# Eight of the 64 state-space units moved ahead of the loop, with an early list of work on four engines

**Profiler page.** The page is one execution under the profiler, slowest core; times in us unless marked ns, Lnnn a source line. Parts: engine busy times, 40 slices in busy tenths (PEclk is TensorE's granted clock), DMA queues, the critical chain, the costliest instruction groups (busy, mean ns, idle before and its releaser), DMA issues.

```text
span 404.3 us, 3888 instructions
## 1 busy us (share of the span) xinstructions
PE 333.3 (82%) x1156; PEld 170.9 (42%) x1156; DVE 339.5 (84%) x514; ACT 229.5 (57%) x353; POOL 253.3 (63%) x185
## 2 busy tenths in 40 slices
PE   0799699999999888668657786678878888699987
PEld 0345457867647532123222342233424434335366
DVE  6699976585674686399999999989999999999673
ACT  2799559755762398845353453558535476445521
POOL 4553751632012300269999997999989999899610
PEclk9999899999999999559999998999999999999999
DMA  8200000000000000413333332233333153323001
GB/s 261 100 1 0 0 2 1 2 1 2 0 8 1 0 0 14 163 61 103 96 104 105 116 116 81 78 101 99 114 104 92 69 152 106 116 54 113 1 2 53
DMA packets 17575, 26.18 MB, mean 65 GB/s; under 512 B 1801, under 2 KB 6418, under 8 KB 17554
## 3 DMA queue, kind: packets, MB, share of 16 engines
q1 hardware_dynamic: 16210, 24.79, 20.0%
q10 hardware_dynamic: 1344, 1.14, 0.9%
HBM read 24.61 MB, written 1.31 MB: 64 GB/s over the span
## 4 chain that ended last, share of the span: by engine, by line
PE 35%; DVE 27%; issue 13%; ACT 11%; POOL 10%; DMA 2%; ACTq 0%; POOLq 0%; DVEq 0%
DVE SCR L1154 14%; DVE SCR L1142 7%; PE PS L309 7%; PE PS L316 7%; ACT PS L854 4%; POOL SCR L1350 4%; POOL XI L1350 2%; DMA ffn_int<-in_ffn_dram 2%; PE PS L405 2%; PE PS L530 2%; POOL SCR L1365 2%; PE PS L400 2%; PE PS L363 1%; PE PS L364 1%; PE PS L436 1%
## 5 line engine op out<-in xcount | busy, mean ns | idle before, releaser
L1154 DVE TENSOR_TENSOR_SCAN SCR<-PS,SCR 128x1024 f32<-128x1024 f32 x64 | 144.9, 2280 | 1.2 <-POOL SCR L1365 1.2
L854 ACT ACTIVATE PS<-DT,nega 128x511 f32<-128x511 f32 x128 | 83.1, 681 | 92.7 <-DVE SCR L1154 92.4
L1350 POOL TENSOR_TENSOR SCR<-SCR,PP 128x1024 f32<-128x1024 f32 x43 | 101.4, 2368 | 11.1 <-DVE SCR L1154 11.1
L530 PE MATMUL PS<-SCR,eye 128*128 128x512 f32 x176 | 85.1, 608 | 7.9 <-POOL SCR L1350 7.8
L1142 DVE TENSOR_TENSOR SCR<-DU,PS 128x1024 f32<-128x1024 f32 x48 | 57.5, 1199 | 1.3 <-PE PS L517 1.3
L1365 POOL TENSOR_TENSOR SCR<-DU,XI 128x512 f32<-128x512 f32 x32 | 41.0, 1281 | 25.6 <-DMA XI<-bc_rows 25.6
L530 PEld LDWEIGHTS PS<-SCR,eye 128*128 128x128 f32 x176 | 33.2, 194 | 41.3 <-issue 26.2
L1350 POOL TENSOR_TENSOR XI<-SCR,PP 128x1024 f32<-128x1024 f32 x20 | 47.5, 2383 | 2.5 <-DVE SCR L1154 2.5
L517 PE MATMUL PS<-H,sel 128*128 128x512 bf16 x48 | 19.8, 413 | 32.0 <-DVE SCR L1142 30.5
L1269 POOL TENSOR_SCALAR rstd<-moments 128x4 f32<-128x4 f32 x19 | 4.3, 224 | 58.4 <-DVE moments L930 57.5
L530 PE MATMUL PS<-XI,eye 128*128 128x512 f32 x80 | 39.6, 619 | 1.2 <-POOL XI L1350 1.2
(11 more groups left out here) (169 smaller groups left out, 585.0 us busy)
## 6 DMA issues: line engine op xcount, KB each, us to landing
PP<-bc_rows SPq DMA_DIRECT2D x64, 256.0 KB, 3.2
XI<-bc_rows SPq DMA_DIRECT2D x16, 256.0 KB, 3.3
out_dram<-X SPq DMA_DIRECT2D x3, 256.0 KB, 3.7
ffn_int<-in_ffn_dram ACTq DMA_DIRECT2D x1, 576.0 KB, 8.5
X<-in_x_dram SPq DMA_DIRECT2D x2, 256.0 KB, 3.7
X<-in_x_dram ACTq DMA_DIRECT2D x2, 256.0 KB, 6.0
sel<-in_sel_dram SPq DMA_DIRECT2D x1, 512.0 KB
att<-in_att_dram SPq DMA_DIRECT2D x1, 256.0 KB, 6.6
```

Of the source, the lines that this page charges most:

```text
L530: last = mm(bank_y[:, h, :], ident, term_ring[n % TERMS][:, h, :], start=False, stop=(n % NS == NS - 1), skip_group_check=True)
L854: last = activation(decay_ring[n % 2][:, h, 1:T], DT[g][:, h, 1:T], ACT.Exp, scale=nega[:, NS * h + s:NS * h + s + 1])
L1154: ve.tensor_tensor_scan(flat(state_ring[r]), flat(decay_ring[r % 2]), flat(drive_ring[r]), 0.0, ALU.mult, ALU.add).then_inc(scanned, 1)
L1350: gp.tensor_tensor(term_ring[n % TERMS], state_ring[r], c_ring[r].unsqueeze(1).to_broadcast([P, DH, T]), ALU.mult).then_inc(weighed, 1)
```

**Timings so far.**

| | us |
|---|---|
| median of 3 runs (405.4 to 405.6) | 405.44 |
| profiled execution, its own time | 406.12 |
| its span in the trace | 404.3 |
| busy: PE, DVE, ACT, POOL | 333.3, 339.5, 229.5, 253.3 |
| start of DU of sequence 0 (L1100) | 119.60 |
| start of the first drive product of the loop (L1142) | 169.23 |
| start of the first scan of the loop (L1154) | 172.30 |
| mean of one half of a decay tile (L854, two per unit) | 0.681 |
| mean of one remainder of the stack (L1092, L1096; DVE, two per sequence) | 0.695, 0.688 |
| mean of one copy of the projection for the convolution (L772, ACT, one per sequence) | 1.023 |
| mean of one of L798, L802, L794, L789 (ACT, one each per sequence) | 0.590, 0.626, 0.588, 0.583 |
| mean of one pass of the spread of B in bfloat16 (L517, PE) | 0.413 |

**Computes.**

```python
xz = xn @ in_proj_w
xi, z = jnp.split(xz, 2, axis=-1)
xc = jax.nn.silu(causal_conv4(xi) + conv_b)        # four taps along the sequence
dbc = xc @ x_proj_w
dt = jax.nn.softplus(dbc[..., :8] @ dt_proj_w + dt_proj_b)
Bm, Cm = dbc[..., 8:24], dbc[..., 24:]             # 16 states
A = -jnp.exp(A_log)
def step(h, inp):
    u_t, dt_t, b_t, c_t = inp
    h = jnp.exp(dt_t[..., None] * A) * h + (dt_t * u_t)[..., None] * b_t[:, None, :]
    return h, jnp.einsum('bds,bs->bd', h, c_t)
y = ys + xc * D_skip
out = (y * jax.nn.silu(z)) @ out_proj_w
```

**Change tried.** Units 0 to 7 (half of sequence 0) leave the loop, which begins with unit 8. Their decay (ACT), drive product (POOL, all eight rows by DMA), scan (DVE) and product with C (POOL) are steps of the front's lists. The first six products stay in six tiles that are free at that time, and POOL adds the last two products to two of these; PE sums the six tiles at the start of the loop. The decays share one PSUM tile, and drives and states have two buffers each.

The convolution reads the projection in PSUM, not a copy in SBUF. The gate projection now comes ahead of the input projection. The row of B is spread by a float32 matmul whose weights are a broadcast column of the identity, in place of one bfloat16 matmul on a stack of three bfloat16 parts, so that the stack and its remainders go; the rows for B, C and the low-rank part are taken in one activation. The lists of PE, ACT, DVE and POOL have a new order. Several semaphores of DVE become one.

```diff
+EARLY = 8
+ACCS = 6
+EARLY_ORDER = (4, 5, 3, 0, 1, 2)
+early_drive, early_state = [tiles(0, 0), tiles(0, 2)], [tiles(0, 4), tiles(0, 6)]
+early_decay_pair, early_sum = PS[0], [DU[q][:] for q in range(1, B)] + [XI[q][:, :, 0:T] for q in range(1, B)]
 # PE
-mm(bank_b, sel[:, s, :], ST[g], start=True, stop=True).then_inc(b_spread, 1)
+mm(bank_b, eye[32:32 + NS, 32 + s:33 + s].to_broadcast([NS, P]), B_ROWS[g], start=True, stop=True).then_inc(b_spread, 1)
+            def early_total(k):
+                if k + ACCS < EARLY:
+                    pe.wait_ge(added_early, k + 1)
+                else:
+                    pe.wait_ge(weighed, k + 1)
+                for h in range(DH):
+                    last = mm(bank_y[:, h, :], ident, early_sum[k][:, h, :], start=False, stop=False, skip_group_check=True)
+                last.then_inc(y_summed, 1)
-            for n in range(NS * B):
+            for n in range(EARLY, NS * B):
...
 # ACT
+            def early_decay(n):
+                act.wait_ge(scalars_set, 3)
+                act.wait_ge(dt_made, 1)
+                act.wait_ge(zeros_early, 1)
+                if n >= 1:
+                    act.wait_ge(scanned, n)
+                for h in range(DH):
+                    last = activation(early_decay_pair[:, h, 1:T], DT[0][:, h, 1:T], ACT.Exp,
+                                      scale=nega[:, NS * h + n:NS * h + n + 1])
+                last.then_inc(decayed, 1)
             def begin_conv(q):
                 act.wait_ge(xi_out, q + 1)
-                activation(XI[q][:, :, 3:T + 3], PS[q][:], ACT.Copy)
-            def take_low(q):
-            def take_bc(q):
-            def take_stack(q):
-            def second_part(q):
+            def take_rows(q):
+                activation(U[q][0:32 + 2 * NS], PA[q][0:32 + 2 * NS], ACT.Identity,
+                           bias=eye[0:32 + 2 * NS, RANK:RANK + 1]).then_inc(rows_taken, 1)
 # end of ACT's list, new
+                    (conv_silu, 0), (silu1, 1), (silu0, 2), (take_rows, 0), (silu2, 1), (softplus, 0),
+                    (third_norm, 3), (early_decay, 0), (silu1, 2), (silu0, 3), (silu2, 2), (early_decay, 1),
+                    (silu1, 3), (skip_weights, 3), (early_decay, 2), (silu2, 3), (early_decay, 3), (fourth_norm, 1),
+                    (early_decay, 4), (keep_gate, 1), (fourth_norm, 2), (begin_conv, 1), (keep_gate, 2),
+                    (early_decay, 5), (fourth_norm, 3), (begin_conv, 2), (conv_silu, 1), (keep_gate, 3),
+                    (early_decay, 6), (begin_conv, 3), (take_rows, 1), (early_decay, 7), (conv_silu, 2),
+                    (conv_silu, 3), (take_rows, 2), (softplus, 1), (take_rows, 3), (softplus, 2), (softplus, 3)):
 # DVE
-                        last = ve.scalar_tensor_tensor(out=XC[q][:, h, :], in0=XI[q][:, h, tap:tap + T],
+                        last = ve.scalar_tensor_tensor(out=XC[q][:, h, late:T], in0=PS[q][:, h, 0:T - late],
-            def first_rest(q):
-            def second_rest(q):
+            def early_scan(n):
+                dve.wait_ge(driven_apart, n + 1)
+                dve.wait_ge(decayed, n + 1)
+                if 2 <= n < 2 + ACCS:
+                    dve.wait_ge(weighed, n - 1)
+                elif n >= 2 + ACCS:
+                    dve.wait_ge(added_early, n - 1 - ACCS)
+                ve.tensor_tensor_scan(flat(early_state[n % 2]), flat(early_decay_pair), flat(early_drive[n % 2]), 0.0,
+                                      ALU.mult, ALU.add).then_inc(scanned, 1)
 # end of DVE's list, new
+                    (normalise3, 3), (hidden1, 1), (first_drive_input, 0), (hidden2, 1), (hidden0, 2),
+                    (early_scan, 0), (add_first_ffn, 1), (hidden1, 2), (fourth_stats, 1), (hidden2, 2),
+                    (early_scan, 1), (hidden0, 3), (add_first_ffn, 2), (fourth_stats, 2), (hidden1, 3),
+                    (early_scan, 2), (hidden2, 3), (normalise4, 1), (early_scan, 3), (add_first_ffn, 3),
+                    (fourth_stats, 3), (normalise4, 2), (early_scan, 4), (normalise4, 3), (convolve, 1),
+                    (early_scan, 5), (convolve, 2), (early_scan, 6), (convolve, 3), (early_scan, 7)):
 # POOL
+            def early_drive_product(n):
+                gp.tensor_tensor(early_drive[n % 2], DU[0][:], b_ring[n % 2].unsqueeze(1).to_broadcast([P, DH, T]),
+                                 ALU.mult).then_inc(driven_apart, 1)
+            def early_weigh(n):
+                dst = early_sum[n] if n < ACCS else early_state[n % 2]
+                gp.tensor_tensor(dst, early_state[n % 2], c_ring[n % RING].unsqueeze(1).to_broadcast([P, DH, T]),
+                                 ALU.mult).then_inc(weighed, 1)
+            def early_add(n):
+                gp.tensor_tensor(early_sum[n % ACCS], early_sum[n % ACCS], early_state[n % 2], ALU.add).then_inc(added_early, 1)
 # end of POOL's list, new
+                    (early_drive_product, 0), (early_drive_product, 1), (early_drive_product, 2), (early_weigh, 0),
+                    (root4, 1), (early_weigh, 1), (early_drive_product, 3), (root4, 2), (early_drive_product, 4),
+                    (early_weigh, 2), (root4, 3), (early_drive_product, 5), (early_drive_product, 6),
+                    (early_weigh, 3), (early_weigh, 4), (early_weigh, 5), (early_drive_product, 7), (early_weigh, 6),
+                    (early_add, 6), (early_weigh, 7), (early_add, 7)):
```

More of the change, by code:

```diff
@@ L42 @@
 TERMS = 6
+EARLY = 8
+ACCS = 6
+EARLY_ORDER = (4, 5, 3, 0, 1, 2)
+SMALL = 4
 EPS = 1e-5
@@ L52, with drive_number, row_number, summed @@
 NVEC = ALOG + DH * NS
+def drive_number(n):
+    return APART * ((n - EARLY) // RING) + n % RING
+def row_number(i):
+    return EARLY + i - EARLY // RING
+def summed(n):
+    return n - EARLY + 1 + ACCS
 def last_ffn(q, j, m=0):
@@ L148, in build @@
         BB = [XI[q][:, 1, :] for q in QS]
-        ST = [H[q][:, 0:T // 2].bitcast(BF16) for q in QS]
         LOW = [U[q][0:RANK + 1, :] for q in QS]
+        B_ROWS = [U[q][32:32 + NS, :] for q in QS]
         PS = [ctx.enter_context(nc.psum_tensor(f"PS{q}", [P, 2, T], F32)) for q in QS]
@@ L186, in build @@
         stats_made, var_eps = sem("stats_made"), sem("var_eps")
-        stats_turn, var_turn = itertools.count(1), itertools.count(1)
+        vector_part = sem("vector_part")
+        stats_turn, var_turn, part_turn = itertools.count(1), itertools.count(1), itertools.count(1)
         x_chan, x_ffn, x_mamba, x_last = (sem(n) for n in ("x_chan", "x_ffn", "x_mamba", "x_last"))
-        shift_set, shift_set4, plain_made, x_plain, ones_set = (
-            sem(n) for n in ("shift_set", "shift_set4", "plain_made", "x_plain", "ones_set"))
+        shift_set, shift_set4, plain_made, x_plain = (
+            sem(n) for n in ("shift_set", "shift_set4", "plain_made", "x_plain"))
         h_made, h2_made, h2_diff, key_mixed, rec_mixed = (
@@ L256, in _, with store_rows @@
             sp.dma_start(outp[:], outp_in).then_inc(loaded_s, 16)
-            sp.dma_start(sel[:], sel_in[:, 0:NS, :]).then_inc(loaded_s, 16)
-            for q in QS:
-                sp.wait_ge(bc_taken, q + 1)
+            def store_rows(q):
+                sp.wait_ge(rows_taken, q + 1)
                 sp.dma_start(bc_rows[q], U[q][32:32 + 2 * NS, :]).then_inc(bc_stored[q], 16)
@@ L270, in load_b, with load_row, load_c @@
                     sp.wait_ge(bc_stored[g], 16)
[L271 to L276, removed]
-            for n in range(NS * B):
+                load_row(row_number(i), g, s)
+            def load_row(k, g, s):
+                if k >= 2:
+                    sp.wait_ge(driven_apart, k - 1)
+                sp.dma_start(b_ring[k % 2], bc_rows[g][s:s + 1, :].to_broadcast([P, T])).then_inc(b_loaded[k % 2], 16)
+            def load_c(n):
                 g, s = divmod(n, NS)
@@ L281, in _ @@
                 sp.dma_start(c_ring[n % RING], bc_rows[g][NS + s:NS + s + 1, :].to_broadcast([P, T])).then_inc(c_loaded[n % RING], 16)
+            store_rows(0)
+            sp.wait_ge(conv_done, 1)
+            sp.wait_ge(bc_stored[0], 16)
+            sp.wait_ge(out_diff, B)
+            sp.wait_ge(kept_diff, B)
+            sp.wait_ge(added_diff, B)
+            for n in range(EARLY):
+                load_row(n, 0, n)
+                load_c(n)
+            for q in QS[1:]:
+                store_rows(q)
+            load_b(EARLY // RING)
+            for n in range(EARLY, NS * B):
+                load_c(n)
                 if n % RING == 0 and n + RING < NS * B:
@@ L410, in first_down, with gates @@
                      [tile(q, 4 + j) for j in range(HJ)]).then_inc(down_first, 1)
+            def gates(q):
+                pe.wait_ge(loaded_s, 16 * SMALL)
+                pe.wait_ge(xn_made, q + 1)
+                mm(PA[q], inp[:, 2 * P:3 * P], tile(q, 2), start=True, stop=True)
+                mm(PB[q], inp[:, 3 * P:4 * P], tile(q, 2), start=True, stop=True).then_inc(z_out, 1)
             def inputs(q):
-                pe.wait_ge(loaded_s, 80)
```

(83 more changed lines are left out.)

211 lines of the change are left out of this document (102 added, 109 removed).

**After the run.** Change in run time: +2.4%.

| | before | after |
|---|---|---|
| median, us | 405.52 (4 runs) | 415.12 (413.77 to 417.32, 4 runs) |
| span of the profiled execution, us | 404.3 | 415.5 |
| start of DU of sequence 0 | 119.60 | 114.31 |
| start of the loop's first drive product | 169.23 | 183.65 |
| from there to the end of the span | 235.07 | 231.85 |

The kernel is slower: the ratio of after to before is 1.0236, with a 95% interval of 1.021 to 1.0262. Sequence 0 did come forward by 5 us, but the loop starts 14.4 us later, and its 56 units take nearly as long as the 64 did. Without 25.4 us of DVE work the loop and what follows it would have taken 235.1 - 25.4 = 209.7 us; they took 231.85 us, 22.2 us more. So -25.4 + 14.4 + 22.2 = +11.2 us of span. The profiled execution is the longest of the four (417.32 us), so that the spans differ by 11.2 us where the medians differ by 9.6 us.

The account below looks back on a forecast made before the run. The prediction took DVE to bound the loop, with POOL close behind. From 405.4 us it took off 25.4 us of DVE work and added 6 us for a later loop start: 386 us, range 377 to 396 us.

Parts of the forecast that it names:

- the float32 spread of B costs PE about 0.43 us more per unit, hidden under a scan: In the loop: the float32 matmul spreading B adds about 0.43 us of PE per unit, hidden under DVE's 2.280 us scan.
- 25.4 us come off the loop: In the loop: eight units fewer take 8 scans and 6 drive products off DVE, 18.2 + 7.2 = 25.4 us.
- the loop starts some 6 us later: In the front: early work on DVE, POOL and ACT delays the loop's start by some 6 us.
- eight scans of 18.2 us: In the front: DVE's about 18 us idle plus 5.5 us from dropped remainders just fit these early scans.
- the tighter place: In the front: ACT's 10.9 us of half decays match dropped copies (11 us), but some ten more table loads make 13 us.
- The rival that was named: In the front: waits in ACT's and POOL's lists add say 30 us, giving 410 us; chance of slower 0.06.

**Why the prediction was wrong.**

The forecast was 386 us, within 377 to 396 us; the kernel took 415.12 us.

**The step that failed: "the float32 spread of B costs PE about 0.43 us more per unit, hidden under a scan".** This is the main cause. A spread is the matmul that copies a row of B to all partitions for a unit (one state of one sequence); the change made it float32. When the changed kernel was given back a bfloat16 spread and nothing else (without the lower 16 bits of B), it took 398.11 us, 17.0 us less and faster than the kernel before (ratio 0.9788, 0.9741 to 0.9835); when the kernel before was given the float32 spread and nothing else, it took 419.75 us, 14 us more.

Two things were wrong in the step. The first is the size. The forecast gives no row for its 0.43 us; float32 matmuls in a row take 0.86 us each (the four records at 204.30 us below), which is 0.45 us more than the 0.413 us of a bfloat16 spread before. But a spread does not stand in a row of its kind. Between the sums, a float32 spread holds PE for 1.05 us on the chain of waits (193.22 us below) and a bfloat16 one for 0.33 us, which is 0.72 us of difference. The first spread of the loop took 2.05 us in the change (at 181.57 us below, where TensorE was granted 0.50 of its clock, 1.2 GHz), and 0.43 us with the bfloat16 spread (start us, us, what; L550 is the spread):

```profile
178.67 0.43 PE PS L550
...
187.00 0.33 PE PS L550
```

The second is the hiding: the step was judged against DVE's scan of 2.28 us alone, as if PE had nothing else to do, while PE works in order and each spread stands in line behind float32 sums. Here are PE's sums (L575) and spreads (L548) in the steady loop of the change, and the window that they are from:

```profile
L575 PE MATMUL PS<-SCR,eye 128*128 128x512 f32 x144 | 71.8, 623 | 0.8 <-POOL SCR L1441 0.6
L548 PE MATMUL PS<-U,eye 16*128 16x512 f32 x70 | 39.8, 648 | 5.2 <-DVE SCR L1207 5.1
L575 PE MATMUL PS<-XI,eye 128*128 128x512 f32 x64 | 33.1, 642 | 0.7 <-POOL XI L1441 0.7
```

```profile
215.00:396.00 181.00, 170.00 (x428) 68.76 (x428) 165.78 (x126) 90.05 (x141) 156.96 (x92) 0.97 0.29 89
```

In these 52 units PE has 2.02 us of sums a unit (71.8 + 33.1 us), 0.77 us of spread (39.8 us) and about 0.5 us of woven-in projections, 3.27 us busy in all (170.00 us), with waits between its own steps that make the unit 3.48 us. DVE needs 3.16 us of work per unit (160.94 us in 51 units, with the bfloat16 spread), and the unit there is 3.27 us. Before, PE was busy for 2.60 us per unit (150.80 us in 58). The difference of 3.48 and 3.27 us is 11 of the 17 us in 52 units; part of the rest comes at the loop's start, where the clock was low.

The rows of before had the warning in them: PE, busy for 36.84 of 50 us, had 13.2 us free in 15.3 units of 3.27 us, so 0.86 us per unit, and a spread that is 0.72 us longer in three of four units takes 0.54 us of them. Those rows alone do not say that the remaining 0.3 us are too little for a queue that waits for DVE and POOL in every unit; the two exchanges of the spread do. That it is PE is also seen in DVE's idle time: it waited 15.3 us for the spread in the loop, against 1.3 us before, and in the shares of the chain from 215 to 396 us, 57% for sums and spread.

**The step "25.4 us come off the loop" (eight scans and six drive products of DVE) was right as a sum of work, and only so far as DVE stays the limit.** The scan and the drive product kept their lengths. With the bfloat16 spread the time from the first drive product to the end was 396.6 - 179.13 = 217.5 us, against the 209.7 us that 25.4 us less than before would be, and 231.85 us measured for the change: 14.4 of the 22.2 us that were lost there are the spread. With the sums of the six early tiles cut to one column as well it was 393.4 - 180.19 = 213.2 us: another 4.3 us of this stretch are these float32 sums on PE, a term that the forecast left out altogether (the times, 398.11 and 395.36 us, have intervals that overlap). In the change this stretch of the chain reads (L548 is the spread, L559 are the skip products, L568 the early sums, L575 the loop's sums):

```profile
181.57 2.05 PE PS L548 x2
...
187.00 3.71 PE PS L559 x4
190.71 2.51 PE PS L568 x4
193.22 1.05 PE PS L548 x2
194.27 3.63 PE PS L568 x8
197.90 1.05 PE PS L548 x2
198.95 5.35 PE PS L568 x12
204.30 1.72 PE PS L575 x4
206.01 1.06 PE PS L548 x2
```

From 187 to 206 us PE has these sums in its queue, partly while it was still granted 1.2 GHz (0.50 from 180 to 190 us), and each spread and with it each drive product waits behind them. In the time this is worth less than it looks: shortening these sums alone brought the change from 415.12 to 412.56 us, with TensorE granted 0.50 for longer (still from 190 to 200 us, where the change had 0.89).

**The step "the loop starts some 6 us later" was right in direction and too small: it was 14.4 us, and 9.9 us with the bfloat16 spread.** Of those 4.5 us, 1.6 us are the first spread itself (2.05 against 0.43 us). The forecast set eight scans of 18.2 us against idle time of about 18 us plus 5.5 us from the dropped remainders, and called ACT the tighter place because of table loads. In the change's trace DVE was full, 19.93 of 20 us from 140 to 160 us and 9.86 of 10 us from 160 to 170 us. The last convolution on DVE ended at 169.7 us instead of 156.3 us, and what follows it took about as long as before (13.9 against 12.9 us to the first drive product). Idle time in a chain of dependent steps is not free room: the new operations delay the steps behind them. And DVE lost another 9 us to a cost that the forecast does not name: some of its tensor_scalar operations last as long as the POOL operation beside them. In the change's timeline (start, length, engine, line, instruction) four operations of one normalisation (L998) take 1.11 us, and those of the next sequence 7.24 us:

```profile
140.86 1.11 DVE L998 TENSOR_SCALAR SCR<-X,moments,rstd 128x128 f32<-128x128 f32 x4
...
143.17 4.66 POOL L1377 TENSOR_TENSOR SCR<-DU,XI 128x1024 f32<-128x1024 f32 x2
...
144.08 1.46 DVE L993 TENSOR_SCALAR factor<-rstd 128x4 f32<-128x4 f32 x1
...
145.46 0.15 DVE L994 SCALAR_TENSOR_TENSOR shift<-moments,rstd 128x4 f32<-128x4 f32 x1
...
145.53 7.24 DVE L998 TENSOR_SCALAR SCR<-X,moments,rstd 128x128 f32<-128x128 f32 x4
...
147.79 4.65 POOL L1387 TENSOR_TENSOR XI<-SCR,PP 128x1024 f32<-128x1024 f32 x2
...
152.70 4.27 DVE L1144 SCALAR_TENSOR_TENSOR XC<-PS,vec,XC 128x509 f32<-128x509 f32 x6
```

POOL's drive products (L1377) and products with C (L1387) run without a gap from 143.17 to 152.44 us, 2.3 us each. Three of the second four start just behind one of them and last until it has ended, up to 2.387 us; the fourth, after POOL's last, takes about 0.3 us. The twelve operations of sequences 1 to 3 took 0.850 us on average where their kind took 0.344 us in that stretch before; with the three small factors (1.059 against 0.163 us) that is 12 x 0.506 + 3 x 0.896 = 8.8 us. The Trainium skill, "SBUF — State Buffer", section "SBUF: two separate sides", says that VectorE in its two-port mode and GpSimd share a port pair as an exclusive lock held for a whole instruction; the trace agrees as to the waits, with 1.8 us per operation in place of 0.28 us, and whether these operations run in that mode no run here shows.

But taking these operations off DVE did not make the front short. With the twelve moved to ACT, DVE had 12.4 us less to do from 120 to 170 us (35.38 against 47.77 us busy) and ACT 4.1 us more; the loop started 2 us earlier, at 181.66 us, where a run with the change's own front (the one with short early sums) started it at 182.53 us, and the time fell to 411.75 us. DVE then waited for POOL and ACT, whose early steps stand in fixed lists with the rest. Nor did the table loads decide it: with the bfloat16 spread, and the early decays by a function that needs no other table, eleven loads fewer left the time at 396.89 us, against 398.11 us. So neither of the two alone accounts for the 10 us. Which dependency between the early steps of POOL, DVE and ACT sets the front's length stays open: no run took both away, or the early steps alone out of the change.

**The rival that was named** (norms and convolutions of sequences 1 to 3 held back by 30 us, 410 us) had the sign of the outcome and the smaller part of the cause: the front grew by 14.4 us and not by 30. The forecast adds up DVE and POOL in the loop and never PE's whole queue. With the bfloat16 spread and the short early sums together the kernel took 395.36 us, just inside the range; of the 9 us that still part it from 386 us, 5 are the front (the loop started 11.0 us later, not 6) and 3.5 the loop.

**What to carry to other kernels.**

Before work is moved to an engine that "has slack", add up that engine's whole queue per iteration, float32 passes counted in full, and compare it with the limit's time per iteration and not with the one instruction it should hide under: here 0.86 us free per unit did not carry 0.54 us more. Price a change of a matmul's type from how long such a matmul holds the queue where it will stand (1.05 us between the sums), not from a run of them back to back (0.86 us each). And when a bundle of edits is slower, take the cheap one back first: giving back one matmul's type (and with it the lower 16 bits of B) turned a loss of 2.4% into a gain of 2.1%.

**What the runs showed of the hardware.**

A float32 matmul of 512 columns is two records in the profile. Between other matmuls, on the chain, with TensorE granted 0.89 to 1.00 of its clock, it took 1.05 us with 16 rows of weights, where a bfloat16 one is one record and took 0.33 us; fewer rows did not make it cheaper (0.648 us a record with 16 rows, 0.623 and 0.642 us for the sums with 128, from 215 to 396 us). Where TensorE was granted 0.50 of its clock, the same float32 matmul took 2.00 to 2.07 us and a bfloat16 one 0.60 to 0.62 us. The Trainium skill, "FP8 and Floating Point Precision", section "TensorE Precision Notes", counts true float32 as four passes through the array; the ratio of 1.05 to 0.33 us leans that way, and how many passes one record holds no run here shows.

A small tensor_scalar of DVE beside back-to-back POOL operations took up to 2.387 us in place of about 0.34 us, and even one of four elements per partition took 1.46 us in place of 0.16 us, while the scans, which read one operand from PSUM, kept their 2.28 us throughout. Eleven table loads of 1.283 us cost between 1 and 2 us, on an engine that waits for others.
